# A state-space layer's chunk pipeline with part of each chunk's work one step ahead, and the output and piece banks of PSUM exchanged

## What was changed

Overlap, transposes, new state and the copies that belong to them move one chunk ahead on TensorE and VectorE: in the step of T they now serve T+1 (the new state: T). The outputs get two PSUM banks, the pieces one. The pieces and the work for other batches are spread anew over the steps: gathers two in each step, one half of the expert rows in each of two steps, one tap of the convolution in each of four. The Silu of the mixer's inputs gets its own place a step before that of the gate. In `route`, the one-hot matrices are made for 8 tiles at once, from 16-bit operands, with three operations in the place of sixteen.

```diff
             for k in range(choices):
-                for t in range(TILES):
-                    dve.tensor_scalar(at_spot[:, k, t, :], m.counth[:], spot[:, k, t:t + 1], None, ALU.is_equal
-                                      ).then_inc(marked, 1)
-                    dve.tensor_scalar(in_slot[:, k, t, :], m.counth[:, 0:slots], slot[:, k, t:t + 1], m.ids[:, t:t + 1],
-                                      ALU.is_equal, ALU.mult).then_inc(marked, 1)
+                for g in range(TILES // MARK):
+                    T = slice(g * MARK, (g + 1) * MARK)
+                    before = marks + 3 * (k * (TILES // MARK) + g)
+                    A, B = [P, MARK, P], [P, MARK, slots]
+                    dve.tensor_tensor(in_slot[:, k, T, :], m.counth[:, 0:slots].unsqueeze(1).broadcast_to(B),
+                                      slot[:, k, T].unsqueeze(2).broadcast_to(B), ALU.is_equal).then_inc(marked, 1)
+                    dve.tensor_tensor(at_spot[:, k, T, :], m.counth[:].unsqueeze(1).broadcast_to(A),
+                                      spot[:, k, T].unsqueeze(2).broadcast_to(A), ALU.is_equal).then_inc(marked, 1)
+                    dve.wait_ge(marked, before + 1)
+                    dve.tensor_tensor(in_slot[:, k, T, :], in_slot[:, k, T, :], m.ids[:, T].unsqueeze(2).broadcast_to(B),
+                                      ALU.mult).then_inc(marked, 1)
...
-    GATHERS = (1, 1, 1, 4, 4, 3, 2, 0)
+    GATHERS = (2, 2, 2, 2, 2, 2, 2, 2)
...
         if s == 6 and valid(b + 2):
             out += [("n10", b + 2, 0), ("n10", b + 2, 1)]
+        if s == 7 and valid(b + 2):
+            out += [("raw", b + 2, 2, 0), ("raw", b + 2, 3, 0), ("raw", b + 2, 2, 1), ("raw", b + 2, 3, 1)]
         if valid(n):
-            if s == 0:
-                out += [("raw", n, 2, 0), ("raw", n, 3, 0), ("raw", n, 2, 1), ("raw", n, 3, 1)]
-            elif s < 5:
-                out += [("x", n, (s - 1) // 2, (s - 1) % 2)]
-            elif s == 5:
-                out += [("z", n, j, c) for j in range(HALVES) for c in range(NCOL)]
+            if s < 4:
+                out += [("x", n, s // 2, s % 2)]
+            elif s < 6:
+                out += [("z", n, s - 4, 0), ("z", n, s - 4, 1)]
...
-        pre, cs_ps = [psum("pre0"), psum("pre1")], [psum("cs0"), psum("cs1")]
-        tr_ps, gs_ps, y_ps, o_ps = psum("tr"), psum("gs"), psum("y"), psum("o")
+        pre, cs_ps = psum("pre"), [psum("cs0"), psum("cs1")]
+        tr_ps, gs_ps, o_ps, y_ps = psum("tr"), psum("gs"), psum("o"), [psum("y0"), psum("y1")]
...
-                        for i in range(2):
-                            modulate(b + 2, 0, i, read("n10", b + 2, 1), modulated10)
-                    if s == 0 and valid(b):
+                        modulate(b + 2, 0, 0, read("n10", b + 2, 1), modulated10)
+                    if s == 0 and valid(b + 1):
+                        modulate(b + 1, 0, 1, read("n10", b + 1, 1), modulated10)
+                    if s == 3 and valid(b):
                         add_bias(b)
...
-                bank = pre[i % 2]
-                wait(pe, piece_read, i - 1)
+                bank = pre
+                wait(pe, piece_read, i)
...
-                wait(pe, yg_done, T)
+                wait(pe, yg_done, T - 1)
                 for h in range(HEADS):
-                    dst = y_ps[h % 2 * HD:(h % 2 + 1) * HD, h // 2 * P:(h // 2 + 1) * P]
+                    dst = y_ps[T % 2][h % 2 * HD:(h % 2 + 1) * HD, h // 2 * P:(h // 2 + 1) * P]
...
-                    if s == 4 and valid(b + 1):
+                    if s == 3 and valid(b + 1):
                         time_steps(b + 1)
-                    if s == 6 and valid(b + 1):
+                    if s == 5 and valid(b + 1):
                         sums(b + 1)
-                    if valid(b):
-                        overlap(T)
-                    if 0 <= T - 1 < TILES and (T - 1) % BT < UPDATES:
-                        new_state(T - 1)
-                    if valid(b):
-                        turn(T)
                     if 0 <= T + 1 < TILES:
+                        overlap(T + 1)
+                    if valid(b) and s < UPDATES:
+                        new_state(T)
+                    if 0 <= T + 1 < TILES:
+                        turn(T + 1)
                         cumulate(T + 1)
+                    for key in pieces(b, s):
+                        piece(key)
                     if 0 <= T - 2 < TILES:
                         narrow(T - 2)
...
-            def gate(n):
-                r = n % 2
-                act.wait_ge(piece_read, read("z", n, 1, 1))
+            def enter(n):
+                act.wait_ge(piece_read, read("x", n, 1, 1))
                 act.wait_ge(conv_step, (n + 1) * 2 * TAPS)
                 for j in (2, 3, 0, 1):
-                    act.activation(xbc[r][j][:], xbc[r][j][:], ACT.Silu, bias=m.cb1[:, j:j + 1]).then_inc(silu_done, 1)
+                    xs = xbc[n % 2][j]
+                    act.activation(xs[:], xs[:], ACT.Silu, bias=m.cb1[:, j:j + 1]).then_inc(silu_done, 1)
+                act.preload_act_table_set("natural_log_exp_and_others")
...
+            def gate(n):
+                act.wait_ge(piece_read, read("z", n, 1, 1))
                 for j in range(HALVES):
-                    act.activation(sz[r][:, j, :], sz[r][:, j, :], ACT.Silu).then_inc(silu_done, 1)
+                    z = sz[n % 2][:, j, :]
+                    act.activation(z, z, ACT.Silu).then_inc(silu_done, 1)
...
-                    if s == 2 and valid(b + 2):
-                        root(rstd["n10"][:], rstd["n10"][:], n10_var, b + 3, logs, n10_rstd)
-                    if s == 3 and valid(b - 1):
-                        root(rstd["ln"][:], rstd["ln"][:], ln_var, b, logs, ln_rstd)
-                    if s == 4:
+                    if s == 3:
+                        if valid(b - 1):
+                            root(rstd["ln"][:], rstd["ln"][:], ln_var, b, logs, ln_rstd)
                         if valid(b + 1):
                             soften(b + 1)
+                    if s == 4:
+                        if valid(b + 2):
+                            root(rstd["n10"][:], rstd["n10"][:], n10_var, b + 3, logs, n10_rstd)
                         if valid(b - 1):
                             apply(b - 1)
+                    if s == 5 and valid(b + 1):
+                        exps(b + 1)
+                        enter(b + 1)
                     if s == 6 and valid(b + 1):
-                        exps(b + 1)
                         gate(b + 1)
...
-                    if valid(b):
-                        masked(T)
-                    if 0 <= T - 1 < TILES and (T - 1) % BT < UPDATES:
-                        new_state(T - 1)
+                    if s == 2 and valid(b - 1):
+                        scale_out(2 * b - 1)
+                    if s == 6 and valid(b):
+                        scale_out(2 * b)
+                    if 0 <= T + 1 < TILES:
+                        masked(T + 1)
+                    if valid(b) and s < UPDATES:
+                        new_state(T)
                     if s == 1 and valid(b - 1):
                         mean_square(2 * b - 1)
                     if s == 2 and valid(b - 2):
                         read_logits(b - 2)
-                    if s == 4 and valid(b + 1):
+                    if s == 3 and valid(b + 1):
                         bias_steps(b + 1)
                     if s == 5 and valid(b):
                         mean_square(2 * b)
-                    if s == 6 and valid(b + 1):
+                    if s == 5 and valid(b + 1):
                         cumulated(b + 1)
-                    if valid(b):
-                        inputs(T)
-                    if s == 2 and valid(b - 1):
-                        scale_out(2 * b - 1)
-                    if s == 6 and valid(b):
-                        scale_out(2 * b)
-                    if s == 0 and valid(b + 2):
-                        combine(b + 2)
-                    if s == 1 and valid(b + 2):
-                        moments(m.X[:, tiles(b + 2), :], "n10", n10_var)
+                    if 0 <= T + 1 < TILES:
+                        inputs(T + 1)
+                    if s < GROUPS and valid(b + 2):
+                        combine(b + 2, s)
                     if s == 2 and valid(b - 1):
                         dve.wait_ge(rms_done, b * BT)
                         moments(outs[(b - 1) % 2], "ln", ln_var)
+                    if 1 <= s <= TAPS and valid(b + 1):
+                        convolve(b + 1, s - 1)
                     if s == 3:
+                        if valid(b - 1):
+                            shift_norm(b - 1)
+                        if valid(b + 2):
+                            dve.wait_ge(combined, (b + 3) * GROUPS)
+                            moments(m.X[:, tiles(b + 2), :], "n10", n10_var)
+                    if s == 4 and valid(b + 1):
+                        make_steps(b + 1)
+                    if s == 5:
```

(80 more changed lines are left out.)

## The program it belongs to

```python
h = _layernorm(x) * (1 + ca) + sa
zxbcdt = h @ W_in
z, xBC, dt = jnp.split(zxbcdt, [D_INNER, D_INNER + CONV_DIM], axis=-1)
dt = softplus(dt + dt_bias)
xBC = silu(_causal_conv(xBC, conv_w, conv_b))            # four taps
x, B, C = jnp.split(xBC, [D_INNER, D_INNER + D_STATE], axis=-1)
# _ssd, in chunks:
Y_diag = einsum('bcln,bcsn,bhcls,bcshp->bclhp', C, B, L, X)       # overlap C.B times decay L, times inputs
states = einsum('bcln,bhcl,bclhp->bchpn', B, decay_states, X)     # new state of a chunk
Y_off  = einsum('bcln,bchpn,bhcl->bclhp', C, prev, exp(A_cum))    # the state before, read through C
y = (Y_diag + Y_off + x * D) * silu(z)
y = y * rsqrt(mean(y * y) + EPS) * rms_w
h = residual + y @ W_out ; out = layernorm(h) * ln_g + ln_b
x = x + ga * out
```

## The kernel as it stood

| what | value |
|---|---|
| time, median of 3 runs | 1318.97 us (1318.7 to 1322.66) |
| profiled execution | 1321.2 us, span 1319.4 us, granted clock 0.833 |
| TensorE busy | 942.0 us (71%) |
| VectorE busy | 925.7 us (70%) |
| GpSimd busy | 774.6 us (59%) |
| ScalarE busy | 546.5 us (41%) |
| first and last product on GpSimd (`mi_mm`, 32 of them) | start at 848.6 and 1120.7 us |
| GpSimd waited for `mi_gm` of VectorE before `mi_mm` | 90.6 us, 22 times, longest 9.4 us |
| first expert row gathered in `middle` | 770.50 us |

### Profiler output for the unedited kernel

How to read it: one execution, slowest core, us unless ns; L and a number is a source line. 1 busy time by engine, 2 the same in 40 slices (tenths; PEclk the granted TensorE clock), 3 DMA queues, 4 the chain that set the end, 5 groups by cost and what they waited for, 6 DMA issues and landing times. The chain is left out here.

```text
span 1319.4 us, 15166 instructions
## 1 busy us (share of the span) xinstructions
PE 942.0 (71%) x4480; PEld 605.6 (46%) x4480; DVE 925.7 (70%) x2004; ACT 546.5 (41%) x1158; POOL 774.6 (59%) x493
## 2 busy tenths in 40 slices
PE   3858768976897686664499924896987977338940
PEld 3413224422442342232399922465555666328940
DVE  6438799889888998978567746784874758473522
ACT  2254653476346535420134411535354464205630
POOL 0059698779877988840466547775225244216636
PEclk9879888988798898885699966898997888658975
DMA  6034344333444354412133311000000000142213
GB/s 170 0 132 176 118 141 142 145 125 134 143 136 132 119 175 135 137 28 100 27 80 83 78 56 44 23 19 13 1 1 1 17 1 17 33 154 60 68 52 100
DMA packets 62720, 109.34 MB, mean 83 GB/s; under 512 B 10352, under 2 KB 40112, under 8 KB 62512
## 3 DMA queue, kind: packets, MB, share of 16 engines
q1 hardware_dynamic: 55984, 94.74, 22.1%
q0 software_dynamic: 6656, 13.64, 4.4%
HBM read 94.20 MB, written 14.16 MB: 82 GB/s over the span
## 5 line engine op out<-in xcount | busy, mean ns | idle before, releaser
L684 POOL TENSOR_TENSOR ma_bu<-ma_u,ma_row_b 128x1024 f32<-128x1024 f32 x128 | 305.7, 2399 | 75.9 <-DVE decay_ps L763 48.8
L471 PE MATMUL y_ps<-ma_h,ident 128*128 128x512 f32 x512 | 271.0, 671 | 64.2 <-POOL ma_h L691 44.7
L763 DVE TENSOR_TENSOR_SCAN decay_ps<-decay_ps,ma_bu 128x512 f32<-128x512 f32 x192 | 240.4, 1252 | 47.3 <-ACT decay_ps L589 36.9
L589 ACT ACTIVATE decay_ps<-ma_delta,negA 128x512 f32<-128x512 f32 x256 | 172.5, 687 | 202.7 <-DVE ma_h L773 202.2
L1073 POOL DMA_INDIRECT s_rows<-xs,take x112 | 129.2, 1154 | 145.5 <-POOLq L845 90.7
L471 PEld LDWEIGHTS y_ps<-ma_h,ident 128*128 128x128 f32 x512 | 105.6, 214 | 216.5 <-issue 117.9
L1090 PE MATMUL s_up_ps<-s_xt,s_w 128*128 128x128 f32 x896 | 125.9, 287 | 6.9 <-issue 5.1
L773 DVE TENSOR_TENSOR ma_h<-decay_ps,ma_row_c 128x512 f32<-128x512 f32 x192 | 128.7, 671 | 0.0
L1375 POOL TENSOR_TENSOR mi_mm<-mi_dec,mi_gm 128x512 f32<-128x512 f32 x32 | 41.6, 1299 | 143.7 <-DVE mi_gm L1755 90.6
L1090 PEld LDWEIGHTS s_up_ps<-s_xt,s_w 128*128 128x128 f32 x896 | 116.2, 203 | 7.7 <-issue 7.7
L1099 PE MATMUL s_out_ps<-s_w,s_ht 128*128 128x128 f32 x608 | 89.8, 283 | 6.9 <-DVE s_outs L1166 6.8
(11 more groups left out here) (287 smaller groups left out, 1816.4 us busy)
## 6 DMA issues: line engine op xcount, KB each, us to landing
ma_row_b<-bc_rows SPq DMA_DIRECT2D x64, 512.0 KB, 4.1
ma_row_c<-bc_rows SPq DMA_DIRECT2D x64, 512.0 KB, 4.9
ys<-s_outs SPq DMA_DIRECT2D x28, 256.0 KB
w<-in_experts SPq DMA_DIRECT2D x1, 4112.0 KB, 13.3
w<-in_experts SPq DMA_DIRECT2D x1, 3072.0 KB, 10.9
xs<-rows SPq DMA_DIRECT2D x4, 512.0 KB, 3.2
out<-X SPq DMA_DIRECT2D x8, 256.0 KB
s_rows<-xs,take POOLq DMA_INDIRECT x112
```

The lines of the kernel that those rows point to most:

```text
L471: mm = pe.matmul(y_ps[j][:, col(c)], m.ident[:], h[g % HS][:, col(c)], start=False, stop=True, skip_group_check=True)
L589: act.activation(decay[s % DS][:], delta[b % 2][j][:, col(c)], ACT.Exp, scale=m.negA0[:, j, n:n + 1]).then_inc(decay_done, 1)
L684: pool.tensor_tensor(bu[g % BUS][:], u[b % 2][j][:], row_b[q % BS][:], ALU.mult).then_inc(bu_done, 1)
L763: dve.tensor_tensor_scan(dst, d[:], bu[g % BUS][:, col(c)], past if c else 0.0, ALU.mult, ALU.add).then_inc(scan_done, 1)
```

## On the chip

The edit cost 1.9% of the run time.

The changed kernel takes 1347.55 us (median of 10 runs, 1345.37 to 1350.0) against 1322.74 us for the kernel before (10 runs): a ratio of 1.0191, 95% interval 1.0167 to 1.0215. It is slower by some 25 us; 1295 us was forecast.

The account below looks back on a forecast made before the run. The chunk loop was taken as bound by a chain of waits between engines, with TensorE nearest to full but idle 43.55 of 272.00 us. Terms: -26 + 9 - 4 - 3 = -24 us, so 1295 us, range 1274 to 1312.

Parts of the forecast that it names:

- The price of the single piece bank: Chunk loop: 0.5 us more per raw piece plus stalls behind a late ScalarE, 2 to 3 us per batch, about 9 us.
- The strongest way to the other side: Loop: single bank ties TensorE to ScalarE, which awaits VectorE's gating; 64 pieces take 64 us, about 1332 us; chance 0.09.
- the ring: Chunk loop: outputs, VectorE's gating, overlap copy, GpSimd's product, next outputs; breaking it returns about 26 us of TensorE's idle 43.55.
- A lead-in shorter by 4 us: Before the chunk loop: the first Silu can start a step earlier, put at 4 us gained.
- Two output banks: Chunk loop: two banks let outputs run before the bank is gated; no size of its own, part of about 26 us.
- Two more table loads a batch, mostly hidden: Middle stage, ScalarE: splitting the Silu burst adds two table loads of 1.28 us a batch, mostly hidden.
- Routing, 3 us: Routing of both layers: eight groups slightly cheaper at about 1.1 ns an element, eight matmuls left at each end; 3 us gained.

## Looking back

### Why the prediction was wrong

The main cause of the slowdown is the loss of the second PSUM bank for the pieces. Put alone into the kernel before, the single bank costs 39.6 us (1361.77 against 1322.22 us, ratio 1.0285, 95% interval 1.0244 to 1.0325). With the new order and routing kept and only the banks put back as they were, the kernel takes 1318.6 us, 29 us less than the changed kernel's 1347.55 and a ratio of 0.9974 to the kernel before. The second output bank has no part in that: taken away from the changed kernel it leaves 1348.96 us. So the forecast of a gain of 24 us failed first of all in the price of the piece bank, and then in the gain of the new order.

- **The price of the single piece bank** was put at about 9 us: 0.5 us more for each raw piece, and some stalls behind a late ScalarE. This is the term that failed most: it is 29 us in the new order and 39.6 us in the old. Three things were wrong with it. First, the extra time of a piece is larger. With one bank the matmuls of a piece wait for the read of the last one, and the read for the matmuls. At a granted clock of 1.00 the pieces of the gate came 1.82 us apart with one bank and 0.86 to 0.96 us with two, about 0.9 us more. At 0.50 the raw pieces came 2.76 us apart with one bank. Second, only the raw pieces were given a price of their own, 16 of the 64; the pieces of the gate paid the same way. (64 times 0.9 us would be 58 us. Less was measured, so a part stayed hidden behind other waits.) Third, ScalarE comes late by its own order. In the changed kernel a group of four transposes stood in the bank from 925.05 us until ScalarE read it at 930.37, behind a block of Silu between two table loads and the decays; TensorE waited 6.17 us with the next group and, going in order, held back the projection, the mask and the next chunk's outputs. In all TensorE waited 41.8 us for reads of pieces from 850 to 1165 us, where the largest entry of that kind in the kernel before was 1.4 us.
- **The strongest way to the other side** said that the single bank would tie TensorE to ScalarE, and gave 1332 us with a chance of 9%. The direction and the tie were right. Its number came as near as it did by two errors against each other: it took 64 us for the pieces, where 29 us were measured, and a gain of some 50 us from the rest, where the new order and routing with the old banks gain about 4 us. And ScalarE was late because of its own Silu blocks and table loads in the rows looked at, not because it waited for VectorE's gating.
- **26 us of TensorE's idle time back in the loop, from breaking the ring.** GpSimd's wait for VectorE's copy of the overlap did go, from 90.6 to 5.5 us. But that didn't free GpSimd, since the wait moved to ScalarE: all 120.0 us that GpSimd idles before its product now end 0.13 to 0.14 us after ScalarE's decays (53.1 of 143.7 us before), and it waits 36.3 us for the other decays of ScalarE (1.0 us before). TensorE's idle time in the loop stayed at 42.87 us, against 43.55. With the banks as before, it is 33.1 us and the loop shrinks by 14.0 us (271.0 to 257.0), not by 26.
- **A lead-in shorter by 4 us**, since the first Silu could start a step earlier. It started later. With the new order and the banks as before, the first table load comes 79.9 us after the first gathered row, against 68.1, and the first output matmul 101.2 us after it, against 81.2. Between the table load and the first decays two more table loads and the reads of two groups of transposes and of four raw pieces have come in (16.1 us against 8.8). In the part ahead of the table load, VectorE stood idle for 6.5 us after TensorE had made what it needed for the time steps; what held it is open. With the four raw pieces put behind chunk 0 again the lead-in is 95.1 us, but that idle time is then only 1.5 us, so the 6.1 us gained can't be put down to the place of the raw pieces. The single bank lengthens the lead-in from 101.2 to 108.8 us, nearly all of it behind the first table load, which comes at 80.6 us against 79.9. In the old order the single bank alone put that table load at 82.0 us, 13.9 us later. Loop and lead-in together are 358.2 us in the new order with the old banks, against 352.2.
- **Two output banks** were credited with letting the outputs run before the gating. The changed kernel with one output bank takes 1348.96 us (1.0203 against 1.0191): nothing that can be measured.
- **Two more table loads a batch, mostly hidden.** In the lead-in they aren't: four loads of 1.28 us stand ahead of the first decays, where two stood before, and that is 2.6 of the 7.3 us (8.8 to 16.1) by which this stretch has grown. In the loop their share wasn't measured alone.
- **Routing, 3 us.** The sign was right and the size too small: alone it gives a ratio of 0.993 (0.9909 to 0.9951), about 9 us. In the first layer of the changed kernel VectorE needs 19.8 us for the one-hot matrices and not 23.8, and the eight matmuls that are left at the end, which were expected to take some of the gain back, take 0.08 us each in a run (64 in 5.3 us). About 7 of the 9 us can be seen in the two traces. The cost of an element was taken a little low, 1.1 ns: it is 1.19 ns in the operations of 1024 elements (1215 ns) and 1.30 ns in those of 576 (749 ns). The Trainium skill, "VectorE: DVE Perf Modes", section "What auto-detection actually checks", has tensor_tensor at double rate only where every tensor is 16-bit with step 1 or -1. Here all are 16-bit, but one operand repeats one element along the innermost dimension, so its step is neither. By that rule the operations run at the single rate, and the trace agrees: 1215 ns for 1024 elements, where a tensor_tensor of 1024 32-bit elements took 1224 ns (`r_hat<-r_hat,scale_row`).

Beyond the routing, no gain of the change is shown: routing alone is at 0.993 (0.9909 to 0.9951), routing with the new order and the old banks at 0.9974 (0.9947 to 1.0), and the two intervals touch. Roughly added up, the new order takes 14 us out of the loop and puts 19 us into the lead-in, the routing gives 9 us, and the single piece bank costs 29 us, which makes the 25 us measured.

The Trainium skill, "PSUM — Partial Sum Buffer", section "PSUM bank collisions raise a hardware error", says that two engines may not use one bank on the same 32 partitions at once, whichever bytes they touch. So the free half of the output bank, of which a chunk fills 256 of 512 columns, can't serve as the second buffer while VectorE gates the first. No run here shows it.

### What to carry to other kernels

Before a PSUM bank is moved from one stream to another, ask of each stream how long its reader can be late, and count all its pieces, not only the burst that comes first to mind. Here a piece cost about 0.9 us more with one bank even when ScalarE was waiting for it, and TensorE waited 6.17 us where ScalarE was in a block of Silu and table loads (6.86 us, from 921.69 to 928.55) and then made the decays. VectorE reads the outputs first thing in each step, and their second bank bought nothing.

When a wait is to be removed from an engine, look at what it would wait for next. Here the copy of VectorE was made early, and the same engine then waited for the decays of ScalarE. A releaser that the profile doesn't name can often be found by comparing start times with the ends of the other operands' writers.

When work is moved a step ahead, look at the lead-in too: what then stands ahead of the first chunk is paid once in full, on engines that go in order.

### What the runs showed of the hardware

- GpSimd's product started 0.13 to 0.14 us after the end of ScalarE's last decay, in all 28 cases of the changed kernel in which it had been idle, whether the profile named "issue", VectorE or TensorE as the releaser.
- With one bank, reads of pieces of 512 columns by ScalarE came 1.82 us apart at a granted clock of 1.00 and 2.76 us apart at 0.50; with two banks, 0.86 to 0.96 us apart at 1.00. The read itself took 0.60 us in each case, and the pair of matmuls shows as 2.07 us at 0.50 and as 1.13 us at the higher level.
- In the changed kernel the activation ahead of a table load ended at 848.74 us, the load went from 848.76 to 850.04, and the Silu started at 850.05: the switch cost its load of 1.28 us and nothing visible besides.
